# Self attention of a decoder layer on 64x64 tiles of TensorE, with z computed transposed

**Profile.** How to read it: one execution, slowest core, us unless ns; L and a number is a source line. 1 busy time by engine, 2 the same in 40 slices (tenths; PEclk the granted TensorE clock), 3 DMA queues, 4 the chain that set the end, 5 groups by cost and what they waited for, 6 DMA issues and landing times.

```text
span 890.6 us, 25492 instructions
## 1 busy us (share of the span) xinstructions
PE 827.7 (93%) x8626; PEld 742.1 (83%) x8626; DVE 715.9 (80%) x1944; ACT 554.4 (62%) x1336; POOL 235.1 (26%) x346
## 2 busy tenths in 40 slices
PE   4899989999999999999999999999999999978657
PEld 4688787989899897989889898989989898968556
DVE  6566789798888879888887979888797988867564
ACT  5687867576666757566676757666675756634111
POOL 2020111414041231514032141414123141414223
PEclk9999999999999999999999999999999999989778
DMA  6200102213131211212121221303121121212302
GB/s 200 76 18 5 28 4 57 54 23 85 11 93 17 68 37 41 67 12 89 15 80 21 56 50 23 80 9 92 15 68 33 41 63 13 83 32 67 79 11 77
DMA packets 121977, 44.37 MB, mean 50 GB/s; under 512 B 74688, under 2 KB 120896, under 8 KB 121792
## 3 DMA queue, kind: packets, MB, share of 16 engines
q1 hardware_dynamic: 46912, 37.32, 14.3%
q10 hardware_dynamic: 75008, 6.30, 5.1%
HBM read 39.13 MB, written 4.46 MB: 49 GB/s over the span
## 4 chain that ended last, share of the span: by engine, by line
PE 47%; DVE 17%; issue 11%; SPq 8%; DMA 7%; ACT 6%; POOL 4%; DVEq 0%; POOLq 0%; ACTq 0%
PE PS L557 8%; SPq L350 7%; PE PS L448 6%; PE PS L368 4%; PE PS L370 4%; PE PS L433 4%; PE PS L369 4%; DMA CB<-comb_dram 3%; DVE KT L846 3%; PE PS L508 3%; POOL HB L1113 3%; DMA comb_dram<-combT 3%; PE PS L495 2%; PE PS L442 2%; PE PS L414 2%
## 5 line engine op out<-in xcount | busy, mean ns | idle before, releaser
L1113 POOL TENSOR_TENSOR HB<-HB,CB 128x256 f32<-128x256 f32 x192 | 138.4, 731 | 224.7 <-DMA CB<-comb_dram 150.2
L753 ACT ACTIVATE HB<-PS 128x256 f32<-128x256 f32 (+1 forms) x208 | 79.9, 384 | 136.0 <-PE PS L557 98.6
L368 PE MATMUL PS<-x_hi,w_hi 128*128 128x256 f32 (+1 forms) x416 | 131.7, 317 | 0.8 <-ACT tl L738 0.8
L557 PE MATMUL PS<-w2s,HB 128*128 128x128 f32 (+1 forms) x832 | 122.4, 282 | 8.3 <-POOL HB L1113 7.1
L1022 DVE SCALAR_TENSOR_TENSOR HB<-HB,PS 128x256 f32<-128x256 f32 (+1 forms) x208 | 86.4, 415 | 43.5 <-ACT HB L753 43.4
L370 PE MATMUL PS<-x_lo,w_hi 128*128 128x256 f32 (+1 forms) x416 | 119.4, 287 | 0.0
L369 PE MATMUL PS<-x_hi,w_lo 128*128 128x256 f32 (+1 forms) x416 | 119.3, 287 | 0.0
L557 PEld LDWEIGHTS PS<-w2s,HB 128*128 128x128 f32 (+1 forms) x832 | 106.3, 193 | 14.2 <-POOL HB L1113 12.6
L660 ACT COPY zT<-PS 64x256 f32<-64x256 f32 x256 | 93.9, 367 | 7.1 <-PE PS L442 2.8
L1094 POOL TENSOR_TENSOR rs<-ve,half 128x2 f32<-128x2 f32 x48 | 33.3, 694 | 241.2 <-DVE ve L819 241.2
L1024 DVE SCALAR_TENSOR_TENSOR HB<-PS,HB 128x256 f32<-128x256 f32 (+1 forms) x208 | 88.2, 424 | 7.2
(11 more groups left out here) (138 smaller groups left out, 1924.3 us busy)
## 6 DMA issues: line engine op xcount, KB each, us to landing
CB<-comb_dram SPq DMA_DIRECT2D x128, 96.0 KB, 2.5
CB<-comb_dram SPq DMA_DIRECT2D x128, 64.0 KB, 2.5
CB<-comb_dram SPq DMA_DIRECT2D x128, 32.0 KB, 2.3
xin<-in_x SPq DMA_DIRECT2D x16, 128.0 KB, 2.3
xres<-in_x_hba SPq DMA_DIRECT2D x16, 128.0 KB, 2.1
cin<-in_ctx SPq DMA_DIRECT2D x16, 128.0 KB, 2.4
z_dram<-zc ACTq DMA_DIRECT2D x32, 64.0 KB, 3.0
zr<-z_dram ACTq DMA_DIRECT2D x32, 64.0 KB, 1.9
```

The lines of the kernel that those rows point to most:

```text
L368: mm(o, w_hi, x_hi, start=True, stop=False)
L557: last = mm(bank_of("c_dn", 0)[:, t * E:(t + 1) * E], HB[c % 3][0:m, t * P:(t + 1) * P], w2s[0:m, c, :], start=(c == 0 and t == 0), stop=( ...
L753: func(HB[c % 3][0:m, :], bank_of("c_gu", c)[0:m, 0:TG], ACT.Tanh, scale=0.5)\
L1113: nc.gpsimd.tensor_tensor(HB[c % 3][:], HB[c % 3][:], CB[:, c, :], ALU.mult)\
```

**Timings so far.**

| profiled execution | |
|---|---|
| its own time | 892.44 us |
| its span in the trace | 890.6 us |
| granted TensorE clock, mean | 0.975 of full speed |
| TensorE (PE) busy | 827.7 us, 93% |
| its weight loads (PEld) | 742.1 us, 83% |
| VectorE (DVE) busy | 715.9 us, 80% |
| ScalarE (ACT) busy | 554.4 us, 62% |
| GpSimd (POOL) busy | 235.1 us, 26% |
| DMA | 44.37 MB, mean 50 GB/s |

**Reference program.**

```python
def _L0_attn_ref(x, Wq, bq, Wk, bk, Wv, bv, proj):
    q = jnp.einsum('bse,hde->bhsd', x, Wq) + bq[None, :, None, :]
    k = jnp.einsum('bse,hde->bhsd', x, Wk) + bk[None, :, None, :]
    v = jnp.einsum('bse,hde->bhsd', x, Wv) + bv[None, :, None, :]
    causal = jnp.triu(jnp.ones((s, s), bool), 1)
    scores = jnp.einsum('bhsd,bhtd->bhst', q, k) / scale
    scores = jnp.where(causal[None, None], -jnp.inf, scores)
    att = jax.nn.softmax(scores, axis=-1) / scale
    z = jnp.einsum('bhst,bhtd->bhsd', att, v)
    z = z.reshape(b, s, h * dh)      # no transpose of heads and tokens: a row mixes 16 tokens of one head
    return z @ proj
...
x = x + _L0_attn_ref(_layernorm(x), ...)
x = x + _L0_xattn_ref(_layernorm(x), ctx_1024, ctx_1024, ...)
x = x + _L0_ffn_ref(_layernorm(x), ...)
```

**Patch.** Self attention works on quarters of the array: K and V lose their zero blocks, a score product takes 64 rows and 64 columns, and four of them address the four quadrants. The exponentials are multiplied by the inverse sums on GpSimd before they are transposed. The product with V takes V as the stationary side, so z comes out transposed, and the transposes of z and VectorE's scaling of it go; the projection works with 64 rows at a time. The loop over the groups is unrolled whole, the tables of orders and banks are new, and the copies of z through memory and the stores of the output are issued by SyncE instead of ScalarE.

```diff
 # TensorE
-            def a_s(u, g):
...
-                for jj in range(JU):
-                    for b2 in range(2):
-                        b = 2 * p + b2
-                        last = mm(S[64 * b2:64 * b2 + 64, jj * P:(jj + 1) * P],
-                                  QT[:, JU * hf + jj, b * SEQ:(b + 1) * SEQ],
-                                  KT[:, JU * hf + jj, b, :, :].rearrange("p h k -> p (h k)"),
-                                  start=False, stop=True, skip_group_check=True)
+            def a_s(p, g):
...
+                S = [bank_of("a_s", 2 * p + x) for x in range(2)]
...
                 for jj in range(JU):
                     for b2 in range(2):
+                        tok = slice((2 * p + b2) * SEQ, (2 * p + b2 + 1) * SEQ)
+                        for x in range(2):
+                            for h2 in range(2):
+                                o, d = 64 * (h2 ^ x), slice(64 * h2, 64 * h2 + 64)
+                                last = mm(S[x][o:o + 64, jj * P + b2 * SEQ:jj * P + (b2 + 1) * SEQ],
+                                          QT[d, JU * x + jj, tok], KT[d, JU * x + jj, tok],
+                                          start=False, stop=True, skip_group_check=True)
...
             def a_t(u, g):
-                pe.wait_ge(act_ae, NU * g + u + 1)
+                pe.wait_ge(pool_an, NU * g + u + 1)
...
-            def a_pv(u, g):
...
-                for jj in range(JU):
-                    for b2 in range(2):
-                        last = mm(bank_of("a_pv", u)[64 * b2:64 * b2 + 64, jj * P:(jj + 1) * P],
-                                  PTA[:, jj * P + 64 * b2:jj * P + 64 * b2 + 64],
-                                  V[:, 2 * p + b2, JU * hf + jj, :, :].rearrange("p h d -> p (h d)"),
-                                  start=True, stop=True)
+            def a_pv(p, g):
...
+                for x in range(2):
+                    for jj in range(JU):
+                        j = JU * x + jj
+                        for b2 in range(2):
+                            t = slice(64 * b2, 64 * b2 + 64)
+                            for h2 in range(2):
+                                q = jj * P + 64 * (h2 ^ x)
+                                last = mm(bank_of("a_pv", 2 * p + b2)[64 * h2:64 * h2 + 64, j * SEQ:(j + 1) * SEQ],
+                                          V[t, p, h2, j, :], PTA[x][t, q:q + SEQ], start=True, stop=True)
...
-            def a_zt(u, g):
-                wait_banks(pe, g, [("a_pv", u)], [("a_zt", u)])
-                for jj in range(JU):
-                    last = tr(bank_of("a_zt", u)[:, jj * P:(jj + 1) * P], zA[:, jj * P:(jj + 1) * P], ident[:])
-                last.then_inc(pe_azt, 1)
...
-                for r in range(NR2):
-                    last = mm(bank_of("a_pr", p)[:, 0:E], zT[:, r, p, :, :].rearrange("p h c -> p (h c)"),
-                              wproj[:, r, :], start=(r == 0), stop=(r == NR2 - 1))
+                for r in range(NR):
+                    for t in range(2):
+                        d = slice(64 * t, 64 * t + 64)
+                        last = mm(bank_of("a_pr", t)[:, 0:E], zT[d, r, :], wproj[d, r, :],
+                                  start=(r == 0), stop=(r == NR - 1))
 # ScalarE
-                func(KT[0:64, j, :, 0, :], b[0:64, TG:2 * TG].rearrange("p (b k) -> p b k", k=SEQ),
-                     ACT.Identity, bias=bqk[0:64, 1, j:j + 1]).then_inc(act_k, 1)
-                act.wait_ge(dve_k, NJ * g + j + 1)
+                func(KT[:, j, :], b[:, TG:2 * TG], ACT.Identity, bias=bqk[:, 1, j:j + 1])
...
+            def a_zt(n, g):
+                p, b2 = n // 2, n % 2
...
+                copy(zT[:, :, 64 * p:64 * p + 64].rearrange("q r (j b s) -> q b r j s", j=NJ, b=2)[:, b2],
+                     bank_of("a_pv", n)[:].rearrange("q (j s r) -> q r j s", j=NJ, s=NA)).then_inc(free("a_pv", n), 1)
 # VectorE
-            def a_qk(j, g):
...
-                ts(KT[64:128, j, :, 1, :],
-                   bank_of("a_qk", j)[64:128, TG:2 * TG].rearrange("p (b k) -> p b k", k=SEQ),
-                   bqk[64:128, 1, j:j + 1], None, ALU.add).then_inc(dve_k, 1)
...
-            def a_pv(u, g):
...
-                tt(zA[:].rearrange("p (h d) -> p h d", d=DH),
-                   bank_of("a_pv", u)[:].rearrange("p (h d) -> p h d", d=DH),
-                   rA[:, u, :].unsqueeze(2).to_broadcast([P, HU, DH]), ALU.mult)\
-                    .then_inc(free("a_pv", u), 1)
 # GpSimd
+            def a_t(u, g):
+
+                pool.wait_ge(dve_ar, NU * g + u + 1)
+                D = DA[u % 2][:].rearrange("p (h k) -> p h k", k=SEQ)
+                nc.gpsimd.tensor_tensor(D, D, rA[:, u, :].unsqueeze(2).to_broadcast([P, HU, SEQ]), ALU.mult)\
+                    .then_inc(pool_an, 1)
 # all engines
-            for i in range(FIRST):
-                once(i)
-            with eng.Fori(FIRST, GROUPS) as i:
-                once(i)
-            for i in range(GROUPS, GROUPS + LAG):
+            for i in range(GROUPS + LAG):
                 once(i)
```

More of the change, by code:

```diff
@@ L71 @@
-    "vector": """
[L72 to L77, removed]
+        c_ct.0-3 a_pr.0-1 a_xT.0 b_t.3-2 c_gu.4-3 c_gu.5-3 a_qk.0 b_pv.0-2 c_dn.0-3 c_dn.1-3 c_dn.2-3 a_qk.1
@@ new lines @@
+        a_qk.2 a_qk.3 a_qk.4 a_qk.5 c_gu.6-3 a_qk.6 c_dn.3-3 a_qk.7 c_gu.7-3 c_dn.4-3 a_s.0 b_xT.0-1
+        c_dn.5-3 c_gu.8-3 c_gu.9-3 c_dn.6-3 c_dn.7-3 c_gu.10-3 c_gu.11-3 c_dn.8-3 a_s.1 b_qk.0-1 a_t.0
+        c_gu.12-3 b_zt.0-2 a_t.1 c_dn.9-3 b_o.0-2 b_zt.1-2 c_dn.10-3 a_v.0 b_o.1-2 c_dn.11-3 c_dn.12-3 a_v.1
+        a_v.2 b_s.0-1 a_v.3 a_pv.0 a_t.2 a_t.3 c_xT.0-2 b_t.0-1 c_lg.0-2 b_v.0-1 a_pv.1 b_t.1-1 c_gu.0-2
+        c_gu.1-2 c_gu.2-2 b_t.2-1 c_gu.3-2""",
+    "scalar": """
+        b_v.0-2 b_t.2-2 c_ct.0-3 c_gu.0-3 b_s.3-2 c_gu.1-3 a_xT.0 b_t.3-2 c_gu.2-3 c_gu.3-3 a_qk.0 c_gu.4-3
+        a_qk.1 a_qk.2 a_qk.3 a_qk.4 c_gu.5-3 a_qk.5 a_qk.6 c_gu.6-3 a_qk.7 c_gu.7-3 c_gu.8-3 b_xT.0-1
+        c_gu.9-3 a_s.0 c_gu.10-3 a_s.1 c_gu.11-3 b_qk.0-1 a_t.0 b_zt.0-2 c_gu.12-3 a_s.2 b_zt.1-2 a_t.1
+        a_v.0 a_s.3 a_v.1 a_v.2 a_v.3 b_s.0-1 a_zt.0 a_t.2 c_xT.0-2 a_t.3 c_lg.0-2 a_zt.1 b_s.1-1 b_s.2-1
+        b_t.0-1 a_zt.2 a_zt.3 b_t.1-1""",
@@ new lines @@
+    "vector": """
+        c_route.2-3 c_route.3-3 c_xT.0-3 c_route.4-3 c_route.5-3 c_route.6-3 c_route.7-3 c_route.8-3 a_ln.0
+        b_s.3-2 c_gu.0-3 a_norm.0 c_gu.1-3 a_pr.0-1 a_pr.1-1 a_xT.0 c_gu.2-3 b_pv.0-2 c_gu.3-3 c_gu.4-3
+        b_ln.0-1 c_gu.5-3 b_norm.0-1 c_gu.6-3 c_gu.7-3 a_s.0 a_s.1 c_gu.8-3 c_gu.9-3 a_t.0 a_t.1 c_gu.10-3
+        c_gu.11-3 a_s.2 a_s.3 c_gu.12-3 a_t.2 b_o.0-2 b_o.1-2 c_out.0-3 c_ln.0-2 a_t.3 b_s.0-1 c_norm.0-2
+        b_s.1-1 b_s.2-1 c_route.0-2 c_route.1-2""",
@@ L241, in decoder_layer @@
                 place[step, n] = (behind, at)
-        for fill in range(len(BANKS["b_s"])):
-            place["b_s", fill] = place["b_s", 0]
+        for step, each in (("a_s", 2), ("a_pv", 2), ("a_pr", 2), ("b_s", NU)):
+            for fill in reversed(range(len(BANKS[step]))):
+                place[step, fill] = place[step, fill // each]
         def bank_of(step, n):
@@ L257, in before @@
                      if BANKS[other][m] == BANKS[step][n]]
-            if isinstance(g, int):
-                return 0, sum(min(max(g + k, 0), GROUPS) for k in ahead)
-            return len(ahead), sum(ahead)
+            return sum(min(max(g + k, 0), GROUPS) for k in ahead)
         def wait_read(eng, step, n, g):
-            each, past = before(step, n, g)
-            eng.wait_ge(free(step, n), each * g + past + 1 if each else past + 1)
+            eng.wait_ge(free(step, n), before(step, n, g) + 1)
         def wait_banks(pe, g, reads, fills):
@@ L272, in wait_banks @@
                 for step, n in places:
[L273 to L279, removed]
+                    k = BANKS[step][n]
+                    counts[k] = max(counts.get(k, 0), before(step, n, g) + more)
+            for k, count in counts.items():
+                if count > 0:
+                    pe.wait_ge(s_free[int(k)], count)
         def run(eng, engine, walk):
@@ L307, in _ @@
                     (CB[:].rearrange("p c t -> p (c t)")[:, CB_LOWER:CB_LOWER + NE * NE], c_lower, s_w),
-                    (wproj[:].rearrange("p j e -> p (j e)"), w_proj, s_w), (bv_t[:], b_v, s_w),
+                    *((wproj[64 * c:64 * c + 64, r2:NR:2, :],
+                       w_proj[64 * r2:64 * r2 + 64].rearrange("d (r e) -> d r e", e=E), s_w)
+                      for c in range(2) for r2 in range(2)),
+                    *((dst[:, 64 * t:64 * t + 64].rearrange("d (j c) -> d j c", j=NJ),
+                       src.rearrange("d (j t c) -> d t j c", t=2, c=2 * NA)[:, t], s_w)
+                      for dst, src in ((bv_t, b_v), (bcv_t, bc_v)) for t in range(2)),
                     (wc[:].rearrange("p a e -> p (a e)"), wc_qkvo, s_w), (bcqk[:], bc_qk, s_w),
-                    (bcv_t[:], bc_v, s_w), (bo[:], bc_o, s_w), (head[:], c_head, s_w)):
```

(155 more changed lines are left out.)

94 lines of the change are left out of this document (30 added, 64 removed), and 8 rows, old and new, of the table BANKS.

**Effect.** Faster: a run takes 2.8% less time than it did.

The kernel takes 868.38 us after the change (median; 891.91 us before, on the same chip): ratio 0.972, 95% interval 0.9681 to 0.9758. The kernel is faster by 24.5 us; 80 were forecast. The profiled execution took 867.41 us, its span is 865.6 us.

What follows compares the result with a forecast made beforehand. The prediction took TensorE to bound the kernel where the change acts. From 892.6 us it took 90 us of TensorE time and gave back 10 us for waits: about 812 us, 8 in 10 between 772 and 850.

Steps and rivals of the forecast that it cites:

- the sum: Whole kernel: 892.6 - 90 + 10 gives about 812 us, from TensorE steps per group of 256 tokens and waits given back.
- 64x64 products on four quadrants, with the transposes of z gone: Self attention: scores and product with V save 50 us in both, transposes of z 40.0 us; TensorE loses about 90 us.
- A 64x64 record: Scores and product with V: 2048 records each, estimated at 22 ns a record, 45 us a step.
- GpSimd's new 128x512 multiplication: Self attention's exponentials: 64 multiplications of about 1.4 us each, 90 us on top of GpSimd's 235, expected to fit.
- The 10 us given back for waits: Whole kernel: waits that the shorter TensorE stream uncovers, 10 us added back.
- that TensorE time removed comes off the end nearly whole: Between 89 and 445 us: TensorE busy 347.06 of 356 us in fixed order, so time removed there shortens the kernel nearly whole.
- nothing of VectorE's relief is on the path: Self attention: VectorE loses the addition of K's bias and the scaling of z, which gives slack and nothing on the path.

**Why the direction was right and the size wrong.**

The forecast expected 80 us to come off the end, and 24.5 us came off (891.91 us less 867.41). Of the 55 us that are missing, 30 are lost in the first pass of the program, and 25 are what the rest of it gained less than forecast. So two steps failed. The main cause is the first: a one-off product at the start, for which the sum had no term.

**What was right.** The forecast was that 64x64 products on four quadrants, with the transposes of z gone, take about 90 us of TensorE time away. By the groups' busy times they took 105 us: the score products fell from 70.0 to 38.6 us, the products with V from 69.6 to 37.2 us, the transposes' 40.0 us went, and the projection stayed (64.3 to 63.0 us). Counted from the start of each record to the start of the next, without the ends that overlap the next step, it was 82 us. A 64x64 record was estimated at 22 ns and measured 18 to 19. The Trainium skill, page "TensorEngine Tiling (Array Packing)", section "Tiling Modes", says that different tiles can load weights and multiply in parallel. The traces agree: 128 records that followed each other on one tile took 24.4 us, and 12.6 us when they alternated between two. GpSimd's new 128x512 multiplication took 1.04 us against an estimate of 1.4, and TensorE waited for it 4.2 us in the whole run. The 10 us given back for waits were about right too: in the twelve full passes TensorE's idle time rose from 9.6 to 18.1 us.

**The step that failed most: a term that the sum left out, a one-off product at the start.** The change also rewrites the product of the values' bias with the projection, from 16 records on the whole array to 128 on 64 rows and 64 columns, and its loops put 32 in a row on the same quarter of the array. It stands ahead of the first scores. It takes 24.4 us instead of 2.0, nearly all of it at half clock, and little else runs: VectorE is busy for 2.43 of the 26 us from 27 to 53 us. The first pass takes 65.6 us instead of 35.4. With 120 of the 128 records left out the kernel took 844.89 us instead of 867.41: 22.5 us, all of it at the end, and a part of it a clock that stood at half for a shorter time. That is inside the forecast's range of 772 to 850 us, though still 33 us above the 812 us. With the same 128 records alternating between two column halves the kernel took 855.5 us. The edit was in the diff, and the forecast's sum covers only what runs in every group.

**The other step that failed: that TensorE time removed comes off the end nearly whole, and that nothing of VectorE's relief is on the path.** It was read from TensorE being busy for 347 of 356 us. In a full pass 5.1 us of TensorE's work went and 3.2 us came off (50.8 to 47.6 us): 1.2 us went into TensorE's other steps, which took longer, and 0.7 us into waits. And even these 3.2 us are not TensorE's alone, because VectorE lost 106.6 us of work at the same time. In the kernel before, with its loop unrolled, taking out 49 us of TensorE time alone (one of the three products of the experts' gate and up projections) brought 12.0 us, and TensorE waited 12.1 us for the experts' values in the full passes, 0.2 us before. Taking out 66 us of VectorE time, and no matmul, brought 18.3 us; TensorE was then busy for 595 of the 596 us of the full passes, so its waits were gone. Both together brought 32.9 us. So the two engines were close to a tie, and neither set the pace alone. Out of the kernel after, the same 49 us of TensorE time brought 0.5 us, within the spread of its launches: waits for VectorE's routing chain (14.8 us) and for GpSimd's product (30.2 us instead of 16.8) came up, and there was more half clock. A busy share of 97% showed that the order was packed well for the old durations, not that TensorE alone set the pace. How the change's own gain divides between the two engines stays open, because self attention's TensorE time was not taken out by itself. The Trainium skill, page "TensorEngine Tiling (Array Packing)", section "Performance Considerations", warns that tiling speeds up TensorE but not the emptying of PSUM. The trace agrees in part: in the twelve full passes after the change TensorE waits 8.1 and 2.5 us for ScalarE's copies of PTB and zT out of PSUM, where before it waited 6.9 us for VectorE's step DA, which reads PSUM too.

**A smaller loss: the clock.** Before the change no spell of half clock falls between 123 and 792 us. After it there are five from 132 to 678 us. Four of them fall into the twelve full passes, and these four passes take 48.8 to 49.0 us where most others take 46.7 to 46.9: about 2 us each, 8 us in all. What TensorE did before one of them:

```profile
244.65 2.05 PE L525 MATMUL PS<-Vc,PTB 128*64 128x18 f32 x64
247.59 2.76 PE L574 MATMUL PS<-w2s,HB 128*128 128x128 f32 x12 [0.90 <-POOL HB L1086]
250.00 0.56 PE L385 MATMUL PS<-xT_hi,wqk_hi 128*128 128x256 f32 x1
```

These are 64 records of only 18 columns, then 0.9 us of waiting; the clock is recorded at half from 248.1 us. The new order puts these two steps next to each other in every full pass, but the clock fell only where the wait between them was long: 0.8 to 1.1 us in the four passes with a spell, at most 0.6 us in the eight others. In the kernel before the transposes of z follow these records without a wait in the full passes, and the clock stays up. So it goes with the wait, and not with the order alone; no run changed the wait by itself.

**Does it add up?** By the trace, the start of the program gained 3.6 us, the first pass lost 30.2, the second and third gained 4.0, the twelve full passes 38.7 and the end 9.0: 25 us. In a full pass, 5.1 us of work less, 1.2 us of longer steps and 0.7 us of waits give the 3.2 us. With the products at the start cut to 8 records the first pass still takes 43.0 us, 7.6 more than before the change; where these come from stays open. The loop was probably not part of it: in the kernel before the unrolled passes ahead of the loop took 50.8 us like those in it, but no run unrolled it alone. Why TensorE's other steps took longer, beyond the spells of half clock, and what the new orders and the copies issued by SyncE gave or cost by themselves, stays open, since the old orders do not fit the new steps.

**What to carry to other kernels.**

Before counting an engine's saved time as time off the end, take some of its work away where it is simple to do and see what the end gives back: here 49 us of TensorE at 97% busy were worth 12 us. Take a step's cost from the starts of its records, since sums by group count overlapping ends: 105 us by group were 82 us by starts. In a diff, look for one-off work at the start that changes its shape along with the loop's, because little overlaps it: here it cost 22.5 us. On an array cut into quadrants the order of the loops counts: let consecutive products go to different quarters, which halved the time of 128 records (24.4 to 12.6 us).

**What the runs showed of the hardware that was not expected.**

- 64x64 records with 64 columns on four quadrants in turn cost 18 to 19 ns each; 64x64 records with 128 columns on one quarter cost 190 ns each, nearly all at half clock (24.4 us for 128), and 99 ns when two column halves alternate (12.6 us).
- The clock fell to half at 22.8 us, 0.8 us into the products and after 2.6 us of waiting ahead of them, and stayed there for 30.7 us, while the products on one quarter of the array ran and for 7 us after them, although TensorE was busy for 24.3 of the 26 us from 27 to 53 us. With two column halves alternating this first spell lasted 17.1 us, with 8 records 6.8 us.
- Less work for TensorE went with more half clock: 90.5 us at half in the kernel after, 123.8 us with one of its experts' products removed.
- In the full passes of the kernel after, waits of 0.8 to 1.1 us behind 64 records of 18 columns were each followed by a spell of half clock (four of four), waits of up to 0.6 us by none (none of eight).
